# ViT block on one core: stores of turned queries and keys issued by ScalarE, values loaded for two tiles at once, way into the attention loop reordered

## The chip, the cores and the metric

One core of a Trainium2 chip. The metric is the device time of one execution in microseconds, as the median of several runs of one program. Times inside an execution come from one profiled run and count from the start of its span.

## The reference

A vision transformer block on 32 images of 38 tokens (36 patches of 16 x 16 pixels and two class tokens), 256 channels wide.

```python
h = patches @ w.T + b, two class tokens ahead, + pos
x = layernorm(h)
q, k, v = x @ Wq.T, x @ Wk.T, x @ Wv.T        # 16 heads of 16
q, k = layernorm(q) * gq + bq, layernorm(k) * gk + bk   # per head
att = softmax(causal(q @ k.T)) @ v
h = h + att @ Wo.T + bo
z = layernorm(layernorm(h)) * gamma + beta
abel = gelu(z @ abel_w + abel_b)
moe = (top 2 of 8 experts of z, weighted) @ expm(g0) @ expm(g1) @ expm(g2)
gate = sigmoid([abel, moe] @ gc_w + gc_b)
h = h + residual + abel * (1 - gate) + moe * gate
```

## The kernel before

The tokens are cut into 11 tiles of 114 rows: three images of 38 tokens (the last tile holds two images). The program is written by hand, one instruction stream for each engine, with semaphores between them; the order in each stream is the order of the code. Its stages are the patch embedding (TensorE line 1333), queries, keys and values of each tile (lines 1378 and 1383), the attention loop (one step a tile), the gate logits and the routing, the experts (25 slots, lines 1612 and 1621), and the rotation and output at the end. The matrix exponentials of three generators (line 1525) are fitted in between.

The change concerns the attention loop and the way into it. For each tile `t`:

- GpSimd scales the normed queries and keys (`norm`, line 476), TensorE transposes them into a PSUM bank (`turn_qk`, line 1421).
- ScalarE copies them out with gain and bias to one of two staging buffers, `stage(t)` in `patch_sb` (`keep_qk`, lines 628 and 633, three instructions), and raises `stage_set`.
- SyncE stores the staging buffer to one of three slots in DRAM, `qk_rows` (`store_qk`, line 367), and raises `d_stage`; then it loads the slot back in another layout, three loads of queries to `qd_sb` (line 359) and three of keys to `kc_sb` (line 360) (`load_qk`), which raise `d_qk`. A tile's scores need all six.
- Values take a like way: `v_sb` is stored to `v_rows` (line 373) and loaded back three times, each time in two pieces, to one of four places in `vrep_sb` (`load_v`, line 347); GpSimd spreads them (`spread`, line 487).
- TensorE makes the scores (`scores`, a mask at line 1430 and the products at 1433, two halves), VectorE takes the maximum away (`shift`), ScalarE takes the exponential (`exp_half`, line 639), TensorE transposes the probabilities (`turn_probs`, line 1446), ScalarE copies them (`keep_pT`, lines 645 and 647), TensorE multiplies them with the values (`values`, line 1459).

Step `t` of the loop on TensorE is: scores of tile t+1, probabilities of tile t turned, output of tile t-2 (line 1475), values of tile t, attention of tile t-1 turned (line 1357), queries and keys of tile t+4 turned. Tiles 0 to 3 are turned and stored before the loop, between the last products for queries, keys and values. Two places hold a `busy` product (line 1481), whose result nobody reads.

SyncE's loop, the order that the change takes apart:

```python
for t in range(NT - 3):
    if t + RING < NT:
        load_v(t + RING)
    load_qk(t + 3)
    if t + 4 < NT:
        store_qk(t + 4)
```

Each of these functions begins with waits: `load_qk(t)` for the landing of store t (`d_stage`) and for the scores of tile t-3, `store_qk(t)` for the copies (`stage_set`) and for the loads of tile t-3 from the same DRAM slot. SyncE's queue works through them in order.

## Time and profile before

| | us |
|---|---|
| median of 3 runs | 332.23 |
| lowest and highest | 330.74, 335.12 |
| profiled execution | 331.8 |
| its span | 329.6 |
| TensorE busy in the span | 305.2 (93%) |
| mean granted clock of TensorE | 0.969 of full speed |

The span runs from the first to the last recorded instruction; the 2.2 us between it and the execution's time lie around it. Busy time of TensorE counts a matmul at whichever clock it ran, so a stretch at the lower of the two levels (1.2 GHz instead of 2.4, 0.50 in the records) is fully busy and still slow.

### The profile page before, as it was taken

The page shows a single profiled execution, that of the slowest core. Times are in us where ns is not written, and L with a number is a line of the kernel's source. Part 1 is how long each engine was busy: PE and PEld are TensorE (multiplying, and loading weights), DVE is VectorE, ACT ScalarE, POOL GpSimd, SP SyncE. Part 2 cuts the span into 40 slices and gives each one's busy share as a digit, 9 for nine tenths or more (in the row PEclk, how much of TensorE's full clock was granted, in tenths as well). Part 3 has the DMA queues.
Part 4 walks back from the last instruction along what each step waited for, and adds up shares of the span by engine and source line. Part 5 has one row for each costly group of instructions (what it writes and reads, how often), then busy time and mean ns, then how long its engine had stood idle before and what let it go on. Part 6 is the DMA issues. An engine that isn't in the chain of part 4 may idle for free.

```text
span 329.6 us, 5945 instructions
## 1 busy us (share of the span) xinstructions
PE 305.2 (93%) x1792; PEld 257.6 (78%) x1792; DVE 176.2 (53%) x503; ACT 148.2 (45%) x361; POOL 145.0 (44%) x161
## 2 busy tenths in 40 slices
PE   4999999969989798989999899999999999999895
PEld 3887555557877698978788789889998999989773
DVE  0246547554674637778979278768412232222476
ACT  0201455753652514275443675424253465554183
POOL 3001465303864544658002247777773345542261
PEclk9999999997997959799997999999999999999999
DMA  7582615689655665229623356555552366671563
GB/s 242 170 289 84 237 61 171 174 187 199 139 134 125 168 140 129 43 66 415 223 94 94 88 170 188 173 144 154 167 157 88 94 196 204 183 240 48 182 194 94
DMA packets 41301, 52.31 MB, mean 159 GB/s; under 512 B 20816, under 2 KB 33550, under 8 KB 41016
## 3 DMA queue, kind: packets, MB, share of 16 engines
q1 hardware_dynamic: 37720, 44.07, 45.2%
q0 software_dynamic: 2400, 6.56, 6.7%
q10 hardware_dynamic: 1152, 1.32, 1.3%
q8 instruction: 15, 0.25, 0.3%
q14 instruction: 14, 0.11, 0.1%
HBM read 40.86 MB, written 11.07 MB: 158 GB/s over the span
## 4 chain that ended last, share of the span: by engine, by line
PE 66%; DMA 14%; SPq 7%; DVE 7%; ACT 2%; issue 2%; POOL 0%; DVEq 0%; ACTq 0%
PE banks L1612 13%; PE banks L1621 13%; PE banks L1525 11%; DMA qk_rows<-patch_sb 10%; PE banks L1333 8%; PE banks L1378 4%; SPq L359 4%; SPq L360 3%; DVE h_sb L1321 2%; PE banks L1518 2%; PE banks L1383 2%; PE banks L1599 2%; PE banks L1459 2%; PE banks L1433 2%; PE banks L1475 2%
## 5 line engine op out<-in xcount | busy, mean ns | idle before, releaser
L1612 PE MATMUL banks<-qn_sb,w_sb 128*128 128x128 f32 x400 | 49.0, 276 | 0.9 <-issue 0.9
L1612 PEld LDWEIGHTS banks<-qn_sb,w_sb 128*128 128x128 f32 x400 | 46.7, 192 | 1.5 <-issue 1.3
L1621 PE MATMUL banks<-w_sb,sq_sb 128*128 x200 | 47.1, 379 | 0.0
L550 POOL DMA_INDIRECT y_rows<-pT_sb,sidx_sb x25 | 24.9, 996 | 42.6 <-DVE pT_sb L1254 42.0
L544 POOL DMA_INDIRECT qn_sb<-z_rows,gidx_sb x25 | 26.7, 1068 | 37.4 <-DVE gidx_sb L1156 20.6
L1621 PEld LDWEIGHTS banks<-w_sb,sq_sb 128*128 128x128 f32 x200 | 36.7, 190 | 4.3
L723 ACT ACTIVATE qn_sb<-banks,col_sb 128x128 f32<-128x128 f32 x50 | 20.2, 455 | 43.2 <-PE banks L1599 43.2
L734 ACT ACTIVATE sq_sb<-banks,col_sb 128x128 f32<-128x128 f32 x100 | 31.5, 364 | 13.3 <-PE banks L1612 13.0
L1254 DVE TENSOR_TENSOR pT_sb<-banks,p_sb 128x256 f32<-128x256 f32 x25 | 10.6, 424 | 48.3 <-PE banks L1621 45.6
L1333 PE MATMUL banks<-patch_sb,wtok_sb 128*128 128x252 f32 (+1 forms) x120 | 26.9, 386 | 4.2 <-DMA wtok_sb<-in_w_tok 4.2
L1333 PEld LDWEIGHTS banks<-patch_sb,wtok_sb 128*128 128x128 f32 x120 | 22.8, 209 | 7.1 <-DMA wtok_sb<-in_w_tok 4.8
L1459 PEld LDWEIGHTS banks<-vd_sb,pT_sb 114*114 114x114 f32 x132 | 19.4, 189 | 4.5 <-issue 3.3
L1433 PEld LDWEIGHTS banks<-kc_sb,qd_sb 96*114 96x114 f32 x176 | 22.1, 196 | 0.3 <-issue 0.3
L1433 PE MATMUL banks<-kc_sb,qd_sb 96*114 96x76 f32 x176 | 22.3, 276 | 0.0
L498 POOL TENSOR_TENSOR att_sb<-p_sb 114x256 f32<-114x256 f32 x11 | 8.1, 741 | 31.7 <-DVE p_sb L985 31.7
L1459 PE MATMUL banks<-vd_sb,pT_sb 114*114 114x147 f32 x132 | 20.5, 298 | 1.1 <-ACT pT_sb L645 1.1
L1378 PE MATMUL banks<-wqkv_sb,h_sb 128*114 128x512 f32 x44 | 20.7, 592 | 0.0
L961 DVE TENSOR_REDUCE mx_sb<-banks 114x8 f32<-114x304 f32 x22 | 10.3, 469 | 12.0 <-PE banks L1433 11.8
L645 ACT ACTIVATE pT_sb<-banks 114x456 f32<-114x456 f32 x11 | 6.1, 551 | 23.2 <-PE banks L1446 23.2
L487 POOL TENSOR_TENSOR vd_sb<-vrep_sb,con_sb 114x768 f32<-114x768 f32 x11 | 16.2, 1476 | 0.0
L476 POOL TENSOR_TENSOR qn_sb<-qk_sb,wtok_sb 114x512 f32<-114x512 f32 x11 | 11.6, 1058 | 7.9 <-DVE wtok_sb L928 7.2
L1475 PE MATMUL banks<-wo_sb,attT_sb 128*114 128x256 f32 x44 | 14.0, 448 | 0.0
(246 smaller groups left out, 585.1 us busy)
## 6 DMA issues: line engine op xcount, KB each, us to landing
w_sb<-in_w SPq DMA_DIRECT2D x25, 512.0 KB, 3.8
w_sb<-in_w SPq DMA_DIRECT2D x1, 4096.0 KB, 12.8
qk_rows<-patch_sb SPq DMA_DIRECT2D x11, 342.0 KB, 4.2
vrep_sb<-v_rows SPq DMA_DIRECT2D x33, 108.0 KB
kc_sb<-qk_rows SPq DMA_DIRECT2D x33, 76.0 KB, 2.3
patch_sb<-in_patches SPq DMA_DIRECT2D x3, 756.0 KB, 4.5
qk_sb<-y_rows SPq DMA_DIRECT2D x10, 224.0 KB, 4.5
v_rows<-v_sb SPq DMA_DIRECT2D x11, 114.0 KB
```

The lines of the kernel that those rows point to most:

```text
L544: pool.indirect_dma_start(out=xs_sb[:, s * D:(s + 1) * D], out_offset=None, in_=z_dram, in_offset=bass.IndirectOffsetOnAxis(ap=gidx_sb[:, ...
L550: pool.indirect_dma_start(out=y_dram, out_offset=bass.IndirectOffsetOnAxis(ap=sidx_sb[:, j:j + 1], axis=0), in_=ys_sb[:, s * D:(s + 1) * D ...
L723: last = nc.scalar.activation(xsT_sb[:, (2 * s + c) * 128:(2 * s + c + 1) * 128], bank[1][:, c * 128:(c + 1) * 128], ACT.Identity, scale=c ...
L734: last = nc.scalar.activation(hidT_sb[:, s * HID + c * 128:s * HID + (c + 1) * 128], bank[2 + 2 * s + c // 2][:, (c % 2) * 128:(c % 2 + 1) ...
L1333: return nc.tensor.matmul(embed_out(g, c), wtok_sb[:, k * D + c * 128:k * D + (c + 1) * 128], patch_sb[:, at + k * w:at + (k + 1) * w], st ...
L1378: last = nc.tensor.matmul(bank[4 + s][0:T, :], hT(t, k), wqkv_sb[:, k * 3 * D:k * 3 * D + 2 * D], start=(k == 0), stop=(k == 1))
L1433: last = nc.tensor.matmul(bank[4 + hf][0:T, n * 2 * SEQ:(n + 1) * 2 * SEQ], qd_sb[0:96, q0:q0 + T], kc_sb[0:96, k0:k0 + 2 * SEQ], start=Fa ...
L1459: last = nc.tensor.matmul(bank[6 + n // 3][0:T, n % 3 * IPT * VW:(n % 3 * IPT + w) * VW], pT_sb[0:w * SEQ, n * T:(n + 1) * T], vd_sb[0:w * ...
L1475: last = nc.tensor.matmul(bank[3][0:T, 0:D], attT_sb[:, k * T:(k + 1) * T], wo_sb[:, k * D:(k + 1) * D], start=(k == 0), stop=(k == 1))
L1525: last = nc.tensor.matmul(dst[:, m * D:(m + 1) * D], xT[:, k * D + m * 128:k * D + (m + 1) * 128], y[:, k * D:(k + 1) * D], start=(k == 0) ...
L1612: last = nc.tensor.matmul(bank[2 + 2 * s + c // 2][:, (c % 2) * 128:(c % 2 + 1) * 128], w1_sb[:, w0:w0 + 128], xsT_sb[:, (2 * s + k) * 128 ...
L1621: last = nc.tensor.matmul(bank[6 + s][:, 0:D], hidT_sb[:, s * HID + k * 128:s * HID + (k + 1) * 128], w2_sb[:, ds(e * 4 * D + k * D, D)], ...
```

## The change

Three things are changed. ScalarE issues the eleven stores of turned queries and keys, each right behind its own copies (in `keep_qk`), instead of SyncE; for tiles 0 and 1 it issues the three query loads too (`load_q`), while SyncE issues the key loads. SyncE loads the values of two tiles with one set of six transfers (`load_v` for even tiles), with two semaphores instead of four. And the way into the loop is reordered: the copies of tile 3 come after the first exponentials, one `busy` product stands between the scores of tiles 0 and 1 in place of two before and one after them, and the transposes of tile 4 move from the end of step 0 to step 1, behind the scores of tile 2. The load of the transposed generators (`gens_t`) goes behind the loads of tile 3.

```diff
@@ -290,6 +290,18 @@
         def stage(t):
             return stage_sb[:, t % 2 * 2 * QKW:(t % 2 + 1) * 2 * QKW].rearrange("p (h c) -> p h c", h=2)
 
+        def q_block(t, i):
+            s, r = t % QRING, slice(32 * i, 32 * i + 32)
+            rows = qk_dram[s].rearrange("(n r) c -> r n c", r=32)
+            qd = qd_sb[r, s * NH // 2 * T:(s + 1) * NH // 2 * T].rearrange("p (n m) -> p n m", m=T)
+            return qd[:, :, SEQ * i:SEQ * (i + 1)], rows[:, :, SEQ * i:SEQ * (i + 1)]
+
+        def k_block(t, i):
+            s, r = t % QRING, slice(32 * i, 32 * i + 32)
+            rows = qk_dram[s].rearrange("(n r) c -> r n c", r=32)
+            return (kc_sb[r, s * CH:(s + 1) * CH].rearrange("p (n c) -> p n c", c=2 * SEQ),
+                    rows[:, :, T + 2 * SEQ * i:T + 2 * SEQ * (i + 1)])
+
         def att_bank(t):
             return bank[2][:, 0:2 * T] if t >= NT - 2 else bank[1][:, 256:256 + 2 * T]
 
@@ -337,60 +349,47 @@
                 sp.dma_start(lead[1:B, c * 2 * D:(c + 1) * 2 * D], con_sb[1:B, K_LOW:K_LOW + 2 * D]).then_inc(d_lead, 16)
 
             def load_v(t):
-                sp.wait_ge(d_v[t % RING], 16 * (t // RING + 1))
+                end = min(t + 2, NT)
+                for k in range(t, end):
+                    sp.wait_ge(d_v[k % RING], 16 * (k // RING + 1))
                 if t >= RING:
-                    sp.wait_ge(v_spread, t - RING + 1)
-                at = t % RING * IPT * D
-                rows = v_dram[t * T:(t + 1) * T, :].rearrange("(i j) d -> j i d", j=SEQ)
+                    sp.wait_ge(v_spread, t - RING + 2)
+                at, n = t % RING * IPT * D, (end - t) * IPT * D
+                rows = v_dram[t * T:end * T, :].rearrange("(i j) d -> j i d", j=SEQ)
                 for g in range(IPT):
                     for a, b in ((0, 36), (36, SEQ)):
-                        sp.dma_start(vrep_sb[g * SEQ + a:g * SEQ + b, at:at + IPT * D].rearrange("p (i d) -> p i d", d=D),
-                                     rows[a:b]).then_inc(d_vrep[t % RING], 16)
+                        sp.dma_start(vrep_sb[g * SEQ + a:g * SEQ + b, at:at + n].rearrange("p (i d) -> p i d", d=D),
+                                     rows[a:b]).then_inc(d_vrep[t // 2 % 2], 16)
 
             def load_qk(t):
                 sp.wait_ge(d_stage[t % 2], 16 * (t // 2 + 1))
                 if t >= QRING:
                     sp.wait_ge(scored, 2 * (t - QRING + 1))
-                s = t % QRING
-                rows = qk_dram[s].rearrange("(n r) c -> r n c", r=32)
                 for i in range(IPT):
-                    r = slice(32 * i, 32 * i + 32)
-                    qd = qd_sb[r, s * NH // 2 * T:(s + 1) * NH // 2 * T].rearrange("p (n m) -> p n m", m=T)
-                    sp.dma_start(qd[:, :, SEQ * i:SEQ * (i + 1)], rows[:, :, SEQ * i:SEQ * (i + 1)]).then_inc(d_qk[s], 16)
-                    sp.dma_start(kc_sb[r, s * CH:(s + 1) * CH].rearrange("p (n c) -> p n c", c=2 * SEQ),
-                                 rows[:, :, T + 2 * SEQ * i:T + 2 * SEQ * (i + 1)]).then_inc(d_qk[s], 16)
-
-            def store_qk(t):
-                sp.wait_ge(stage_set, t + 1)
-                if t >= QRING:
-                    sp.wait_ge(d_qk[t % QRING], 96 * (t // QRING))
-                sp.dma_start(qk_dram[t % QRING].rearrange("(h p) c -> p h c", h=2), stage(t)).then_inc(d_stage[t % 2], 16)
+                    if t >= 2:
+                        sp.dma_start(*q_block(t, i)).then_inc(d_qk[t % QRING], 16)
+                    sp.dma_start(*k_block(t, i)).then_inc(d_qk[t % QRING], 16)
 
             for t in range(NT):
+                if t == 9:
+                    sp.wait_ge(q_cleared, 3)
+                    load_qk(0)
+                if t == 10:
+                    load_qk(1)
                 sp.wait_ge(v_kept_cr, t + 3)
                 if t >= RING:
                     sp.wait_ge(d_v[t % RING], 16 * (t // RING))
                 sp.dma_start(v_dram[t * T:(t + 1) * T, :], v_sb[0:T, t * D:(t + 1) * D]).then_inc(d_v[t % RING], 16)
-                if 1 <= t <= RING:
-                    load_v(t - 1)
-                if t == 7:
-                    store_qk(0)
-                if t == 8:
-                    store_qk(1)
-                if t == 9:
-                    sp.wait_ge(q_cleared, 3)
-                    load_qk(0)
-                    store_qk(2)
-            load_qk(1)
-            store_qk(3)
+                if t == 2:
+                    load_v(0)
             load_qk(2)
+            load_v(2)
+            load_qk(3)
             sp.dma_start(aT_sb[:, :], gens_t).then_inc(d_gen, 16)
-            for t in range(NT - 3):
-                if t + RING < NT:
-                    load_v(t + RING)
-                load_qk(t + 3)
-                if t + 4 < NT:
-                    store_qk(t + 4)
+            for t in range(4, NT):
+                load_qk(t)
+                if t % 2 == 0:
+                    load_v(t)
             sp.wait_ge(pv_made, NT)
             sp.dma_start(w2_sb[:, :], w2).then_inc(d_exp, 16)
             sp.wait_ge(h1_added_c1, NT + 1)
@@ -479,7 +478,7 @@
                                    ALU.mult).then_inc(qkn_set, 1)
 
             def spread(t):
-                pool.wait_ge(d_vrep[t % RING], 96 * (t // RING + 1))
+                pool.wait_ge(d_vrep[t // 2 % 2], 96 * (t // RING + 1))
                 if t >= 2:
                     pool.wait_ge(pv_made, t - 1)
                 v0, r0 = t % 2 * NH * VW, t % RING * IPT * D
@@ -623,7 +622,7 @@
             root(0)
             def keep_qk(t):
                 act.wait_ge(qk_turned, t + 1)
-                if t >= 2:
+                if t > 2:
                     act.wait_ge(d_stage[t % 2], 16 * (t // 2))
                 nc.scalar.activation(stage(t)[:, :, 0:T], bank[2][:, 0:2 * T].rearrange("p (h m) -> p h m", h=2), ACT.Identity,
                                      scale=col(C_GQ), bias=col(C_BQ))
@@ -632,6 +631,17 @@
                 for a in range(2):
                     last = nc.scalar.activation(dst[:, :, :, a, :], src, ACT.Identity, scale=col(C_GK + a), bias=col(C_BK + a))
                 last.then_inc(stage_set, 1)
+                act.wait_ge(stage_set, t + 1)
+                if t >= QRING:
+                    act.wait_ge(d_qk[t % QRING], 96 * (t // QRING))
+                act.dma_start(qk_dram[t % QRING].rearrange("(h p) c -> p h c", h=2), stage(t)).then_inc(d_stage[t % 2], 16)
+
+            def load_q(t):
+                if t == 0:
+                    act.wait_ge(q_cleared, 3)
+                act.wait_ge(d_stage[t % 2], 16)
+                for i in range(IPT):
+                    act.dma_start(*q_block(t, i)).then_inc(d_qk[t % QRING], 16)
 
             def exp_half(t, s, hf):
                 act.wait_ge(shifted_cr, 2 * t + hf + 3)
@@ -664,13 +674,17 @@
 
             for t in range(EARLY, NT):
                 qkv_step(t, t % 2)
-                if 7 <= t < 10:
+                if 7 <= t < 9:
                     keep_qk(t - 7)
+                if t == 9:
+                    load_q(0)
+                    keep_qk(2)
+            load_q(1)
             root(1)
             nc.scalar.activation(al_sb[:, 78:79], con_sb[:, K_ZERO:K_ZERO + 1], ACT.Exp)
-            keep_qk(3)
             exp_half(0, 0, 0)
             exp_half(0, 0, 1)
+            keep_qk(3)
             attn_tiles(attn_step)
             act.wait_ge(qk_turned, NT)
             nc.scalar.activation(count_sb[0:T, :].rearrange("p (m a) -> p m a", a=2 * NT),
@@ -1483,15 +1497,15 @@
             def attn_step(t, s):
                 if ahead(t, 1):
                     scores(t + 1)
-                if t == 0:
-                    busy(1)
+                if t == 1:
+                    turn_qk(4)
                 turn_probs(t, s)
                 if behind(t, 2):
                     output(t - 2)
                 values(t, s)
                 if behind(t, 1) and ahead(t, 1):
                     turn_att(t - 1, 1 - s)
-                if ahead(t, 4):
+                if t > 0 and ahead(t, 4):
                     turn_qk(t + 4)
 
             pe.wait_ge(h_kept_cr, NT + 2)
@@ -1503,8 +1517,8 @@
             pe.wait_ge(n_part, 1)
             nc.tensor.matmul(bank[7][:, 256:384], con_sb[:, K_ONE:K_ONE + 128], most_sb, start=True, stop=True).then_inc(n_max, 1)
             turn_qk(3)
-            busy(2)
             scores(0)
+            busy(1)
             attn_tiles(attn_step)
             def turn_z(t, s):
                 pe.wait_ge(zrow_set, t + 1)
```

SyncE in the loop, before: `qd_sb` and `kc_sb` are the loads of queries and keys of one tile, `qk_rows` the store of the next, `vrep_sb` the values of a later one.

```order
L360 DMA kc_sb<-qk_rows 32x8x76
L359 DMA qd_sb<-qk_rows 32x8x38
L360 DMA kc_sb<-qk_rows 32x8x76
L367 DMA qk_rows<-patch_sb 128x2x342 [waits d_qk1,stage_set]
L347 DMA vrep_sb<-v_rows 36x3x256 [waits v_spread,d_v1]
L347 DMA vrep_sb<-v_rows 2x3x256
```

And now, from the loads of one tile to those of the next and the values of two tiles (36x6x256 instead of 36x3x256):

```order
L370 DMA qd_sb<-qk_rows 32x8x38
L371 DMA kc_sb<-qk_rows 32x8x76
L370 DMA qd_sb<-qk_rows 32x8x38 [waits scored,d_stage0]
L371 DMA kc_sb<-qk_rows 32x8x76
L370 DMA qd_sb<-qk_rows 32x8x38
L371 DMA kc_sb<-qk_rows 32x8x76
L370 DMA qd_sb<-qk_rows 32x8x38
L371 DMA kc_sb<-qk_rows 32x8x76
L361 DMA vrep_sb<-v_rows 36x6x256 [waits v_spread,d_v3,d_v2]
L361 DMA vrep_sb<-v_rows 2x6x256
```

No store stands between the loads of two tiles any more, and values come behind every second tile.

ScalarE on the way into the loop, before: `qk_sb` and `sq_sb` are the copy and the squares of a tile's queries and keys, `patch_sb` the staging buffer; the rows run from tile 8 to tile 10.

```order
L605 ACTIVATE qk_sb<-banks,r_sb 114x512 [waits qk_made]
L607 ACTIVATE sq_sb<-banks,r_sb 114x512 [waits ss_set_cr]
L628 ACTIVATE patch_sb<-banks,col_sb 128x2x114 [waits qk_turned]
L633 ACTIVATE patch_sb<-banks,col_sb 128x2x3x38 x2
L605 ACTIVATE qk_sb<-banks,r_sb 114x512 [waits qk_made]
L607 ACTIVATE sq_sb<-banks,r_sb 114x512 [waits ss_set_cr]
L628 ACTIVATE patch_sb<-banks,col_sb 128x2x114 [waits d_stage0,qk_turned]
L633 ACTIVATE patch_sb<-banks,col_sb 128x2x3x38 x2
L605 ACTIVATE qk_sb<-banks,r_sb 114x512 [waits qk_made]
L607 ACTIVATE sq_sb<-banks,r_sb 114x512 [waits ss_set_cr]
```

And now, from tile 9 on:

```order
L604 ACTIVATE qk_sb<-banks,r_sb 114x512 [waits qk_made]
L606 ACTIVATE sq_sb<-banks,r_sb 114x512 [waits ss_set_cr]
L644 DMA qd_sb<-qk_rows 32x8x38 [waits d_stage0,q_cleared]
L644 DMA qd_sb<-qk_rows 32x8x38 x2
L627 ACTIVATE patch_sb<-banks,col_sb 128x2x114 [waits qk_turned]
L632 ACTIVATE patch_sb<-banks,col_sb 128x2x3x38 x2
L637 DMA qk_rows<-patch_sb 128x2x342 [waits stage_set]
L604 ACTIVATE qk_sb<-banks,r_sb 114x512 [waits qk_made]
L606 ACTIVATE sq_sb<-banks,r_sb 114x512 [waits ss_set_cr]
L644 DMA qd_sb<-qk_rows 32x8x38 [waits d_stage1]
L644 DMA qd_sb<-qk_rows 32x8x38 x2
```

The query loads of tile 0, the store of tile 2 and then the query loads of tile 1 have come in between, the first and the last with a wait for a store's landing; the copy and squares of tile 10 stand behind the first two.

TensorE from the end of step 0 into step 1, before (`qn_sb`: queries and keys turned; `kc_sb,qd_sb`: scores; `p_sb`: probabilities turned):

```order
L1421 MATMUL banks<-con_sb,qn_sb 128x114 x4
L1430 MATMUL banks<-maskb_sb,idb_sb 114x304
L1433 MATMUL banks<-kc_sb,qd_sb 114x76 x4
L1430 MATMUL banks<-maskb_sb,idb_sb 114x304
L1433 MATMUL banks<-kc_sb,qd_sb 114x76 x4
L1446 MATMUL banks<-con_sb,p_sb 114x114 x5
```

And now:

```order
L1444 MATMUL banks<-maskb_sb,idb_sb 114x304
L1447 MATMUL banks<-kc_sb,qd_sb 114x76 x4
L1444 MATMUL banks<-maskb_sb,idb_sb 114x304
L1447 MATMUL banks<-kc_sb,qd_sb 114x76 x4
L1435 MATMUL banks<-con_sb,qn_sb 128x114 x4
L1460 MATMUL banks<-con_sb,p_sb 114x114 x5
```

The transposes of tile 4 have moved from ahead of the scores of tile 2 to behind them, ahead of tile 1's probabilities.

## Rows read from the trace of the kernel before

**Rows 1.** Page, chain that ended last: shares by engine, then by line.

```profile
PE 66%; DMA 14%; SPq 7%; DVE 7%; ACT 2%; issue 2%; POOL 0%; DVEq 0%; ACTq 0%
PE banks L1612 13%; PE banks L1621 13%; PE banks L1525 11%; DMA qk_rows<-patch_sb 10%; PE banks L1333 8%; PE banks L1378 4%; SPq L359 4%; SPq L360 3%; DVE h_sb L1321 2%; PE banks L1518 2%; PE banks L1383 2%; PE banks L1599 2%; PE banks L1459 2%; PE banks L1433 2%; PE banks L1475 2%
```

**Rows 2.** Windows, all engines: one step, a slow step, the loop.

```profile
core 0: us, PE busy (x) PEld busy (x) DVE busy (x) ACT busy (x) POOL busy (x), PEclk, DMA share, GB/s
...
86.57:92.14 5.57, 5.57 (x49) 5.20 (x47) 4.17 (x11) 3.26 (x9) 3.91 (x4) 1.00 0.61 144
...
115.33:124.25 8.92, 8.92 (x47) 8.23 (x47) 3.24 (x9) 1.72 (x6) 3.45 (x4) 0.62 0.62 144
...
86.57:137.41 50.84, 45.68 (x316) 41.22 (x315) 29.68 (x84) 21.23 (x53) 27.59 (x27) 0.87 0.54 127
```

**Rows 3.** Waits of the engines, 86 to 138 us: total, times, longest.

```profile
PE banks L1430 <- DMA kc_sb<-qk_rows: 5.2, 4, 1.8
```

**Rows 4.** Timeline of TensorE: start, us, instruction, idle before and its releaser.

```profile
97.31 0.55 PE L1421 MATMUL banks<-con_sb,qn_sb 114*128 114x114 f32 x4
99.63 0.34 PE L1430 MATMUL banks<-maskb_sb,idb_sb 114*114 114x304 bf16 x1 [1.77 <-DMA kc_sb<-qk_rows]
```

**Rows 5.** Waits of SyncE's queue, 86 to 138 us.

```profile
SPq L359 <- DMA qk_rows<-patch_sb: 13.2, 7, 3.0
```

**Rows 6.** Timeline of SyncE's queue, loop.

```profile
89.98 0.40 SPq L367 DMA_DIRECT2D qk_rows<-patch_sb  x1
90.48 2.11 SPq L347 DMA_DIRECT2D vrep_sb<-v_rows  x6
95.00 0.31 SPq L359 DMA_DIRECT2D qd_sb<-qk_rows  x1
...
97.32 0.45 SPq L360 DMA_DIRECT2D kc_sb<-qk_rows  x1
97.87 0.40 SPq L367 DMA_DIRECT2D qk_rows<-patch_sb  x1
...
106.30 0.40 SPq L367 DMA_DIRECT2D qk_rows<-patch_sb  x1
```

**Rows 7.** Timeline of ScalarE, loop.

```profile
94.53 0.55 ACT L645 ACTIVATE pT_sb<-banks 114x456 f32<-114x456 f32 x1 [0.78 <-PE banks L1446]
...
98.35 0.96 ACT L633 ACTIVATE patch_sb<-banks,col_sb 128x228 f32<-128x228 f32 x2
```

**Rows 8.** Line 367, the store: issue times (ns) and landings.

```profile
L367 SPq DMA_DIRECT2D qk_rows<-patch_sb x11: 377/397/453, 58.3 to 128.8; - x11
...
DMA to landing us min/median/max: 3.8/4.2/5.6
```

**Rows 9.** Line 360, loads of keys: landings.

```profile
DMA to landing us min/median/max: 2.1/2.3/6.1
```

**Rows 10.** Timeline of ScalarE, way in.

```profile
60.32 0.97 ACT L633 ACTIVATE patch_sb<-banks,col_sb 128x228 f32<-128x228 f32 x2
...
62.19 0.68 ACT L607 ACTIVATE sq_sb<-banks,r_sb 114x512 f32<-114x512 f32 x1
...
65.92 0.70 ACT L607 ACTIVATE sq_sb<-banks,r_sb 114x512 f32<-114x512 f32 x1
67.69 0.39 ACT L619 ACTIVATE w_sb<-ss_sb 114x224 f32<-114x224 f32 x1 [1.06 <-DVE ss_sb L915]
...
69.39 0.20 ACT L670 ACTIVATE al_sb<-con_sb 128x1 f32<-128x1 f32 x1
...
72.21 0.46 ACT L639 ACTIVATE p_sb<-p_sb 114x304 f32<-114x304 f32 x1 [0.43 <-DVE p_sb L963]
```

**Rows 11.** Chain that ended last: the first store.

```profile
58.34 5.63 DMA qk_rows<-patch_sb
```

**Rows 12.** Timeline of TensorE, way in.

```profile
73.21 0.34 PE L1430 MATMUL banks<-maskb_sb,idb_sb 114*114 114x304 bf16 x1 [2.11 <-DMA kc_sb<-qk_rows]
...
77.42 0.96 PE L1446 MATMUL banks<-con_sb,p_sb 114*114 114x114 f32 x6
```

2 lines of the change are left out of this document (1 added, 1 removed).

## Prediction

> **What bounds the kernel now.** I read the chain that ended last first. TensorE holds 66% of it, which is no surprise, but 14% are transfers and 7% SyncE's queue, and by line the largest of these is the store of turned queries and keys, 10% of the span [rows 1]. It belongs to the attention loop and the way into it, so I read the loop by stretches, each from the scores of one tile to the scores of the next. The reader is to see that a step can take 5.57 us, with TensorE busy all the time at granted clock 1.00, and that from the scores of tile 3 (86.57) to those of tile 10 (137.41) seven steps take 50.84, or 7.26 each, at a mean clock of 0.87 [rows 2]. Seven at 5.57 would be 39.0. The missing 11.8 us have two parts. TensorE waits four times for keys to land, 5.2 us in all [rows 3], as in [rows 4], where the transposes of 97.31 are followed only at 99.63 by the next scores. After some of these waits the granted clock goes to its lower level, and a step that has no wait inside takes 8.92 us, at 0.62 [rows 2].
>
> Then SyncE's own queue, because it issues all of these transfers. In every step it waits for the store to land, seven times, 13.2 us [rows 5]. One turn of it reads: store issued at 89.98, six loads of values from 90.48, and at 95.00, once the store has landed, the first of six loads of queries and keys, the last at 97.32; the next store follows at 97.87 [rows 6]. That is 7.9 us, and the order is strict: the store of the next tile stands behind the loads of this one. ScalarE is far ahead of it: its copies of tile 7, turned at 97.31, end at 99.31 [rows 7], and their store is issued at 106.30 [rows 6]. So SyncE's queue sets the step, not data and not TensorE.
>
> **The change, loop.** (1) Eleven stores go from SyncE to ScalarE, behind the copies. The store no longer waits for the loads of the tile before, and SyncE holds only loads. What binds a tile now is one path: transposes start, 2.00 us to the end of ScalarE's copies (97.31 to 98.35 + 0.96) [rows 4, 7]; store to landing 4.2, the median [rows 8]; first to last load issued 2.32 (95.00 to 97.32) [rows 6]; last load to landing 2.3 [rows 9]. With 0.1 of gaps that is 10.9. The transposes of tile t+4 start 5.17 us after the scores of tile t+1 (92.14 to 97.31) [rows 2, 4], and its scores come three steps after those. So three steps last at least 5.17 + 10.9 = 16.1, or 5.36 each, just under TensorE's 5.57. The cover is thin: 0.2 us a step.
>
> (2) What the trace of before doesn't show is stores and loads of two queues in flight together; there a store went first and its queue held only value loads behind it. Lower end: nothing is added, 5.57 a step. Upper end: every store takes the longest seen, 5.6, and every last load 6.1 (the longest, in the crowded stretch ahead of the loop) [rows 8, 9]: 16.1 + 1.4 + 3.8 = 21.3, or 7.1 a step. The DMA engines were busy 0.54 of the loop [rows 2]; the same work in 6 us a step would be 0.54 x 7.26 / 6 = 0.65. I take one us more for the store and one for the loads, near the medians because two thirds busy leaves room: 18.1 / 3 = 6.02 a step. Seven make 42.2 against 50.84, so **-8.7 us** (between -11.8 and -1.2).
>
> (3) ScalarE pays an issue per store, 0.40 by the same instruction on SyncE [rows 8], some 0.45 with gaps. It stands ahead of the copy of the next probabilities, where ScalarE idled 0.78 in each step for TensorE [rows 7]. That idle hides it, with 0.3 to spare; without the cover it would be 7 x 0.45 = 3.2 us. The added wait for its own copies costs their drain alone.
>
> (4) Values for two tiles at once: 33 issue pairs become 18, with the same bytes. Those issues cost SyncE 2.11 us a step, beneath a store's landing [rows 6], so by themselves they free nothing. Now one tile's queries and keys in two stand behind them: per two steps SyncE holds 2 x 2.9 + 2.1, some 8 of 12.0 us. Hidden, cost 0. A group twice as long ahead of a load in the same queue may delay it; that is part of the us added to the loads.
>
> **The change, way in.** On ScalarE the copies of tile 1 end at 61.29; a store (0.45) and the step with the last but one squares, which ended at 62.87, now end at about 63.2 [rows 10]. The store of tile 0 has landed at 58.34 + 4.2 = 62.5 (before it took 5.63 [rows 11], behind value loads in its queue that are no longer there). ScalarE then issues three query loads, 3 x 0.45, to 64.5; copies 1.4 (2.00 less the 0.55 of the transposes [rows 4]), to 65.9; store, 66.4; the last copy and squares 1.3, 67.7 (before 66.62 [rows 10]); three query loads, 69.0; root, table load and its dummy 1.9 (67.69 to 69.59), 70.9; two exponentials 0.46 each, 71.8 (before 72.67) [rows 10]; copies of tile 3, 73.2; store and landing, 77.4; loads 2.32 + 2.3, so tile 3 can be scored at 82.0. TensorE waits about 1.1 us more for the last squares. In return the queries of tile 1 are issued while SyncE issues its keys, and the last of them, issued at 68.6, lands at about 71.0 (2.3, as the keys' loads take [rows 9]). Before, TensorE waited 2.11 and started these scores at 73.21, then ran a filler, and turned the probabilities of tile 0 at 77.42 [rows 12]. Now scores 71.0 to 72.6 and the turn at 72.6: 4.8 earlier.
>
> One piece goes back. The transposes of tile 4 stand ahead of the turn of tile 1's probabilities, and ScalarE copies and stores them before it copies the probabilities: 1.4 + 0.45 + 0.55 [rows 7], less some 0.7 that the turn itself takes (estimated below the 0.96 of [rows 12], which began at the lower clock). That is 1.7 of waiting on TensorE. Scores of tile 3: 86.57 - 4.8 + 1.7 = 83.5, against 82.0 by the transfers, which leaves these 1.5 for contention. **-3.1 us** (bounds: -4.8 without that wait; +1.4 if stores and loads take their longest, 82.0 + 0.8 + 1.4 + 3.8 = 88.0).
>
> **Sum.** -8.7 - 3.1 = -11.8 on the profiled execution's 331.8 (span 329.6): **320.0 us**. Extremes 315.2 and 332.0. The median shown, 332.23, lies 0.4 above that execution. What follows the loop starts from the loop's end, so the gain is passed on whole: the large weight load for the experts is started by the last attention values, and moves along.
>
> **Rivals.** A: the store slows down as it leaves the queue. In its favour: stores took 3.8 to 5.6 even first in their queue [rows 8]. Against: the DMA engines are only half busy [rows 2]. Only issue time would be saved, 7 x 0.45 = 3.2 in the loop and the three query issues, 1.4, on the way in: 331.8 - 4.6 = 327.2. The Trainium skill ("DMA: Bandwidth & Descriptors", section "Issuing engines are not separate DMA queues") says so as a rule: transfers started by ScalarE and SyncE run on the same 16 engines and interleave, so a second issuer saves its issue time alone, usually little beside the transfer. By that rule this rival is the result; the trace speaks against it here, since the place of the store in SyncE's order costs 13.2 us of waiting [rows 5].
>
> B, the slower side: TensorE loses its clock in every step. Now four waits, of up to 1.8 us, are bunched [rows 3]; a transfer path just longer than TensorE's work puts a short wait into each of seven steps. A step at the lower clock took 8.92 [rows 2], 2.9 above the 6.02 of my sum. If all seven do, 7 x (8.92 - 7.26) - 3.1 = +8.5, 340.3. It is slower than before if more than about 0.58 of the steps fall: (50.84 + 3.1 - 42.2) / (7 x 2.9). Against: at 5.36 the path is shorter than the work.
>
> C, the way in fails: ScalarE's queue now holds the last squares behind landings and issues, TensorE idles over 2 us before the first scores, and tile 3 comes at +1.4 instead of -3.1. With the loop's -8.7: 324.5.
>
> **How the numbers follow.** A measurement of this kernel can tell about 2%, 6.6 us, from no change: faster below 325.2, slower above 338.4. Forecast 0.66, with its own range 315 to 325; A 0.17; C 0.10; B 0.07. Faster takes the forecast and four tenths of C, 0.70; slower B, 0.07; within 2% the rest, 0.23. Range 314.5 to 328.5: below, loop and way in at their best; above, A with a us to spare; B and part of C stay out.
>
> **What would show it.** Right: stores in ScalarE's queue at most 0.2 us after their copies; SyncE's wait for stores no longer the longest; stores landing in about 5 us; seven steps in 42 us at a clock above 0.9; scores of tile 3 near 83.5. Wrong: landings over 6 us (A); granted clock under 0.8 over the loop (B); scores of tile 1 later than 73 (C); or ScalarE's probability copies late behind its stores.

## The result, and the profile after

| | us |
|---|---|
| changed kernel, median of 20 (lowest, highest) | 328.37 (324.21, 333.83) |
| kernel before, median of 20 beside it | 330.97 (328.32, 335.21) |
| ratio, with its 95% interval | 0.988 (0.9843 to 0.9916) |
| profiled execution of the changed kernel (its span) | 326.35 (324.2) |

The kernel is 1.2% faster, about a third of the gain forecast with 320.0. Ratios here leave disturbed runs out and medians don't, so the two can differ by up to 0.8%; the text says which it uses.

The profiled execution is 5.45 us shorter than the one of before, which is more than the medians differ by, and the reason will matter: one execution shows one draw of TensorE's clock. First the chain that ended last, after, by engine and by line:

```profile
PE 70%; DMA 12%; DVE 7%; ACT 4%; SPq 4%; issue 2%; ACTq 1%; POOL 0%; DVEq 0%
PE banks L1626 13%; PE banks L1635 13%; PE banks L1539 10%; PE banks L1347 8%; DMA qk_rows<-patch_sb 5%; DMA kc_sb<-qk_rows 4%; PE banks L1392 4%; PE banks L1489 2%; PE banks L1447 2%; PE banks L1473 2%; PE banks L1532 2%; DVE h_sb L1335 2%; PE banks L1397 2%; PE banks L1613 2%; SPq L370 1%
```

Against [rows 1] the store fell from 10% of the chain to 5% and SyncE's queue from 7% to 4%. The loads of keys are there now with 4%: the path from store to keys still ends last in places. Where, the windows show, after, of the way in from the scores of tile 0 to those of tile 3, of the seven steps, of two of these, and of the rest:

```profile
core 0: us, PE busy (x) PEld busy (x) DVE busy (x) ACT busy (x) POOL busy (x), PEclk, DMA share, GB/s
67.71:84.58 16.87, 12.62 (x104) 10.84 (x103) 9.34 (x23) 8.66 (x20) 7.28 (x9) 1.00 0.82 176
84.58:132.25 47.67, 42.17 (x316) 38.27 (x315) 29.64 (x82) 21.23 (x53) 25.72 (x27) 0.93 0.66 156
100.03:107.32 7.29, 7.29 (x47) 6.58 (x48) 3.15 (x9) 1.73 (x6) 3.62 (x4) 0.77 0.67 170
107.32:112.88 5.56, 5.56 (x48) 5.19 (x47) 4.17 (x11) 3.26 (x9) 3.90 (x4) 1.00 0.46 118
132.25:324.20 191.95, 182.61 (x1122) 160.47 (x1120) 106.67 (x317) 94.76 (x244) 91.50 (x97) 0.99 0.50 157
```

Tile 3 is scored at 84.58 (before 86.57), a gain of 2.0. The seven steps take 47.67 (before 50.84 [rows 2]), a gain of 3.2. Behind the loop 191.95 remain, where 329.6 - 137.41 = 192.2 remained, so the gain is passed on.

The seven steps can be split. In one of the kernels below they ran at clock 1.00, with TensorE busy for 38.83 us (its row stands there). So before: 38.8 of work, 45.68 - 38.8 = 6.9 lost to the lower clock, 5.2 waiting. After: 38.8, 42.17 - 38.83 = 3.3, and 5.5 waiting. So the loop's 3.2 us are 3.5 less lost clock and 0.3 more waiting. The waits for keys didn't shrink at all. There are three in place of four [rows 3], each longer, by the waits of TensorE, after, 86 to 150 us:

```profile
PE banks L1444 <- DMA kc_sb<-qk_rows: 5.5, 3, 2.5
```

They stand in TensorE's timeline, after, with two places of the way in ahead of them (start, us, instruction, idle before and its releaser):

```profile
67.02 0.46 PE L1518 MATMUL banks<-pT_sb,con_sb 128*128 128x128 f32 x2 [1.67 <-issue]
...
82.20 1.81 PE L1473 MATMUL banks<-vd_sb,pT_sb 114*114 114x147 f32 x12 [2.07 <-POOL vd_sb L486]
...
92.85 0.34 PE L1444 MATMUL banks<-maskb_sb,idb_sb 114*114 114x304 bf16 x1 [2.53 <-DMA kc_sb<-qk_rows]
...
100.03 0.34 PE L1444 MATMUL banks<-maskb_sb,idb_sb 114*114 114x304 bf16 x1 [1.40 <-DMA kc_sb<-qk_rows]
...
120.18 0.34 PE L1444 MATMUL banks<-maskb_sb,idb_sb 114*114 114x304 bf16 x1 [1.56 <-DMA kc_sb<-qk_rows]
```

The last three are the scores of tiles 4, 5 and 8. What made each late is in SyncE's timeline, after:

```profile
80.41 0.44 SPq L388 DMA_DIRECT2D wqkv_sb<-in_gens_t  x1
88.14 0.30 SPq L370 DMA_DIRECT2D qd_sb<-qk_rows  x1
...
90.46 0.45 SPq L371 DMA_DIRECT2D kc_sb<-qk_rows  x1
91.02 2.11 SPq L361 DMA_DIRECT2D vrep_sb<-v_rows  x6
93.23 0.31 SPq L370 DMA_DIRECT2D qd_sb<-qk_rows  x1
...
95.67 0.45 SPq L371 DMA_DIRECT2D kc_sb<-qk_rows  x1
...
115.30 0.53 SPq L371 DMA_DIRECT2D kc_sb<-qk_rows  x1
115.94 2.06 SPq L361 DMA_DIRECT2D vrep_sb<-v_rows  x6
```

and in the transfers of the chain that ended last, after:

```profile
81.02 7.11 DMA qk_rows<-patch_sb
...
95.67 4.32 DMA kc_sb<-qk_rows
...
115.30 4.84 DMA kc_sb<-qk_rows
```

Tile 4: its store, issued at 81.02, took 7.11 us, beside the generators' load of 80.41; SyncE stood for it until 88.14. Tile 5: the six loads of values for two tiles, 2.11 us of issues at 91.02, stand between the loads of tile 4 and those of tile 5, which follow them at once; the last key load went out at 95.67 and took 4.32, to 99.99, and the scores start at 100.03. Tile 8: a last key load that took 4.84, with the next group of values issued 0.6 us behind it.

ScalarE, after:

```profile
80.03 0.97 ACT L632 ACTIVATE patch_sb<-banks,col_sb 128x228 f32<-128x228 f32 x2
81.02 0.38 ACTq L637 DMA_DIRECT2D qk_rows<-patch_sb  x1
...
86.97 0.55 ACT L655 ACTIVATE pT_sb<-banks 114x456 f32<-114x456 f32 x1 [0.78 <-PE banks L1460]
```

The store goes out 0.02 us after its copies, and the idle ahead of the copy of probabilities is the same 0.78 as before [rows 7]: the issue is hidden. Landings of stores and of key loads, after (two answers, by line):

```profile
L637 ACTq DMA_DIRECT2D qk_rows<-patch_sb x11: 366/382/403, 58.3 to 120.1; - x11
...
DMA to landing us min/median/max: 3.5/4.9/7.1
...
DMA to landing us min/median/max: 2.1/2.5/4.8
```

The medians grew by 0.7 and 0.2 [rows 8, 9], but the tails are what the scores wait for. SyncE's waits, after, 86 to 150 us:

```profile
SPq L370 <- DMA qk_rows<-patch_sb: 20.1, 6, 7.2
```

That is more than before [rows 5], and no sign of a loss by itself: with the stores gone, SyncE arrives early and stands ahead of the loads.

### The profile page after: what moved, and what is told of

It is laid out like the page before. It is cut to its first block, busy times and chain, and to the rows that moved or that the text cites. A ratio compares the mean times of both kernels' runs of the same rounds, so it can differ in the third digit from the quotient of the medians.

```text
span 324.2 us, 5906 instructions
## 1 busy us (share of the span) xinstructions
PE 298.3 (92%) x1788; PEld 253.1 (78%) x1788; DVE 177.1 (55%) x503; ACT 148.3 (46%) x361; POOL 145.1 (45%) x161
## 4 chain that ended last, share of the span: by engine, by line
PE 70%; DMA 12%; DVE 7%; ACT 4%; SPq 4%; issue 2%; ACTq 1%; POOL 0%; DVEq 0%
PE banks L1626 13%; PE banks L1635 13%; PE banks L1539 10%; PE banks L1347 8%; DMA qk_rows<-patch_sb 5%; DMA kc_sb<-qk_rows 4%; PE banks L1392 4%; PE banks L1489 2%; PE banks L1447 2%; PE banks L1473 2%; PE banks L1532 2%; DVE h_sb L1335 2%; PE banks L1397 2%; PE banks L1613 2%; SPq L370 1%
## 5 line engine op out<-in xcount | busy, mean ns | idle before, releaser
L1447 PE MATMUL banks<-kc_sb,qd_sb 96*114 96x76 f32 x176 | 20.1, 259 | 0.0
L1447 PEld LDWEIGHTS banks<-kc_sb,qd_sb 96*114 96x114 f32 x176 | 19.9, 180 | 0.0
L598 ACT ACTIVATE h_sb<-banks 114x256 f32<-114x256 f32 x11 | 3.8, 382 | 20.8 <-PE banks L1380 20.8
```

What stands on the lines that cost most here:

```text
L1447: last = nc.tensor.matmul(bank[4 + hf][0:T, n * 2 * SEQ:(n + 1) * 2 * SEQ], qd_sb[0:96, q0:q0 + T], kc_sb[0:96, k0:k0 + 2 * SEQ], start=Fa ...
```

## The experiments

**One part at a time.** The first set took the two suspects for the late keys, the pairs of values and the generators' load, out of the changed kernel, singly and together, and put the store alone into the kernel before.

`e1_one_tile_values`: the changed kernel with values loaded one tile at a time (and a semaphore for each place again).

```diff
-                end = min(t + 2, NT)
+                end = t + 1
...
-                if t % 2 == 0:
-                    load_v(t)
+                load_v(t)
```

> The changed kernel, but SyncE loads values one tile at a time again (six transfers per tile, behind each tile's queries and keys). Theory 1, bursts: the last key loads of tiles 5 and 8 landed in 4.3 and 4.8 us because a value group of two tiles stood beside them; with single groups they land in 3 us or less, the waits of 1.4 and 1.6 us before those scores go, and the seven steps from the scores of tile 3 to those of tile 10 take about 44 us instead of 47.7: some 3 us faster than the changed kernel, ratio to the kernel before about 0.98. Theory 2, sharing: a store and loads in flight together slow each other whatever the group; landings stay at 4.9 (store) and 2.5 (last keys) and the seven steps stay within 1.5 us of 47.7.

Measured: 324.08 us (median of 6), ratio 0.9787 (0.9706 to 0.9869). The median is 4.3 us below the changed kernel's; by ratios the two intervals overlap a little. The seven steps missed the 44 us expected, as the profiled execution spent much of the loop at the lower clock: 49.33 us, by the windows 38.8 of work, 6.6 of lost clock, 3.9 of waiting. Tiles 5 and 8 have no wait any more, but tiles 7 and 9 have one (1.06 and 1.50).

```profile
82.12:131.45 49.33, 45.44 (x317) 41.55 (x315) 29.82 (x84) 21.23 (x53) 27.55 (x27) 0.86 0.61 150
```

`e2_gens_late`: the changed kernel with the generators' load behind the loop's loads.

```diff
-            sp.dma_start(aT_sb[:, :], gens_t).then_inc(d_gen, 16)
             for t in range(4, NT):
                 load_qk(t)
                 if t % 2 == 0:
                     load_v(t)
+            sp.dma_start(aT_sb[:, :], gens_t).then_inc(d_gen, 16)
```

> The changed kernel, but the load of the transposed generators (768 KB) goes behind the last loads of the loop instead of behind those of tile 3. Theory 1, bursts: the store of tile 4, issued 0.6 us after that load, took 7.1 us to land and made TensorE wait 2.5 us for tile 4; without it this store lands in under 5 us and the scores of tile 4 come 2 to 2.5 us earlier after those of tile 3; the time falls by 1.5 to 3 us against the changed kernel, ratio to the kernel before about 0.98. Theory 2, sharing: the store of tile 4 still takes over 6 us since the loads of tile 3 and the values are beside it; no change beyond 1 us.

Measured: 327.65 (12), ratio 0.9954 (0.9896 to 1.0011): no gain over the changed kernel. The longest store fell from 7.1 to 5.6 us, and tile 4 still waited 1.92 for its keys. So the 7.11 made up at most a part of that wait, and without it the path of tile 4 is still late. Tile 5 doesn't wait here at all, although the same six loads stand between the loads of tiles 4 and 5. The windows of its profiled execution give the floor used above, the seven steps at clock 1.00:

```profile
82.77:126.02 43.25, 38.83 (x316) 35.58 (x315) 29.54 (x84) 21.19 (x53) 26.59 (x27) 1.00 0.70 162
```

`e3_both`: both edits.

> The changed kernel with both: values one tile at a time and the generators' load behind the loop's last loads. Theory 1: the seven steps take 41 to 43 us, no wait for keys over 1 us, ratio to the kernel before 0.965 to 0.975. Theory 2: the seven steps stay above 46 us, ratio about 0.985.

Measured: 326.04 (6), ratio 0.98 (0.971 to 0.9889); waits for keys 2.1 us, the longest store 4.8, the seven steps 45.77 us, more than the 41 to 43 expected. Not better than e1: the generators' place is worth nothing that shows. From e2 it differs by the pairs alone, 0.98 against 0.9954, with intervals that don't overlap: the pairs cost time in the changed kernel, at least with the generators late.

`e4_store_alone`: the kernel before with the eleven stores moved to ScalarE and nothing else.

```diff
-            def store_qk(t):
...
-                if t + 4 < NT:
-                    store_qk(t + 4)
...
                 last.then_inc(stage_set, 1)
+                act.wait_ge(stage_set, t + 1)
+                if t >= QRING:
+                    act.wait_ge(d_qk[t % QRING], 96 * (t // QRING))
+                act.dma_start(qk_dram[t % QRING].rearrange("(h p) c -> p h c", h=2), stage(t)).then_inc(d_stage[t % 2], 16)
```

> The kernel before with one part of the change alone: ScalarE issues the stores of turned queries and keys; values, way in and generators' load as before. My step for the loop (stores out of SyncE's order) says that most of the loop's gain is here: seven steps in 44 to 46 us instead of 50.8, the way in about as before (scores of tile 3 at 86 to 87), ratio 0.98 to 0.985. Theory 2: only the issue time is saved, seven steps at about 48, ratio 0.99 to 0.995.

Measured: 323.24 (6), ratio 0.9841 (0.9774 to 0.9909). One part of the change does at least as well as the whole. Its loop, by the windows, and its waits there:

```profile
86.47:130.62 44.15, 40.50 (x316) 36.93 (x315) 29.53 (x84) 21.20 (x53) 26.51 (x27) 0.96 0.61 144
```

```profile
PE banks L1420 <- DMA kc_sb<-qk_rows: 3.6, 3, 1.9
```

44.15 is 38.8 of work, 1.7 of lost clock and 3.6 of waiting. Against the kernel before that is 5.2 less lost clock and 1.5 less waiting: most of what the store gives here comes through the clock. It is not one lucky draw, as the mean granted clock was 0.983 to 0.989 in all six executions, and 0.968 over the 17 of the kernel before beside them.

**The other direction.** `e5_store_back`: the changed kernel, with SyncE storing tiles 4 to 10 again, each behind the loads of the tile before it.

```diff
+            store_qk(4)
             for t in range(4, NT):
                 load_qk(t)
+                if t + 1 < NT:
+                    store_qk(t + 1)
                 if t % 2 == 0:
                     load_v(t)
...
+                if t >= 4:
+                    return
```

> The changed kernel with its first part undone in the loop: SyncE issues the stores of tiles 4 to 10 again, each behind the loads of the tile before. Theory 1 (the store's place in SyncE's order sets the step, as predicted): seven steps 3 to 5 us longer than in the changed kernel in waiting alone, stores issued 4 us and more after their copies, ratio to the kernel before 0.995 to 1.005. Theory 2 (only issue time): within 1.5 us of the changed kernel, ratio 0.985 to 0.993.

Measured: 334.33 (12), ratio 0.9993 (0.9915 to 1.0071): by time, the gain of the changed kernel is gone, as the first theory expected. The profile does not show that the store's place took it. Its seven steps took 48.63 us with 3.4 of waiting for keys, less than the changed kernel's 5.5, where 3 to 5 more were expected. In this execution the way in failed (looked at below) and tile 3 came late, so the stores of tiles 4 to 7 still went out at most 0.6 us behind their copies. Then SyncE fell behind, up to tile 10, whose copies and store were:

```profile
127.38 0.97 ACT L640 ACTIVATE patch_sb<-banks,col_sb 128x228 f32<-128x228 f32 x2
134.73 0.40 SPq L376 DMA_DIRECT2D qk_rows<-patch_sb  x1
```

That is 6.4 us late. So the store's place does hold SyncE's queue back, but what e5 lost by it and what by the way in stays unseparated.

`e6_no_values`: e3 without the loads of values for tiles 4 to 10 (their output rows are made from other values).

```diff
             for t in range(4, NT):
                 load_qk(t)
-                load_v(t)
```

> As e3_both (one tile at a time, generators late), and the loads of values of tiles 4 to 10 are left out, so that GpSimd spreads the values of tiles 0 to 3 again: these output rows are computed from other values. Nothing but stores and loads of queries and keys is then under way in the loop. Theory 1 (value traffic beside them is what lengthens stores and loads): no wait for keys over 0.5 us from tile 4 on, last key loads land in 2.1 to 2.5 us, seven steps 38 to 40 us where the clock holds. Theory 2 (stores and loads slow each other): stores still land in 4.5 to 5 us, last key loads in 2.5 or more, two or three waits of about 1 us stay.

Measured: 325.08 (4), ratio 0.9693 (0.9573 to 0.9814); 1.7 us of waits for keys, against 2.1 in e3, the longest 0.9 where 0.5 at most was expected. The intervals overlap: what values loaded one at a time still cost does not show. Tile 3 came late in both profiles (95.32 and, in e3, 88.46), which gives the loads a head start, so these two waits say little of the loop.

`e11_store_pairs` and `e12_store_gens_late` add one part each to e4, to price it without the reordered way in: values in pairs behind every second tile's loads, and the generators late. Of e11, the loop:

```diff
...
-            for t in range(NT - 3):
-                if t + RING < NT:
-                    load_v(t + RING)
-                load_qk(t + 3)
+            load_qk(3)
+            for t in range(4, NT):
+                load_qk(t)
+                if t % 2 == 0:
+                    load_v(t)
```

> As e4_store_alone (the kernel before with the stores on ScalarE), and values loaded for two tiles at once behind the loads of every second tile; way in and generators as before. If the pairs cost what e1_one_tile_values gained by undoing them (0.9% of the time against the changed kernel): ratio 0.990 to 0.995, key loads behind or ahead of a pair landing in 4 us and more. If they cost nothing, as predicted: 0.982 to 0.986.

> As e4_store_alone, and the generators' load behind the loop's last loads. In e4 this load stood ahead of the values and the loads of tile 3; in the changed kernel it stood beside the store of tile 4, which took 7.1 us. Theory 1, bursts: the wait for tile 4 (1.9 us in e4) falls below 1 us, ratio 0.975 to 0.982. Theory 2: it is the path from the transposes of tile 4 that sets this wait, generators or not: ratio as e4, 0.984.

Measured: e11 328.71 (12), ratio 0.9975 (0.9945 to 1.0006); e12 325.80 (12), ratio 0.9839 (0.9788 to 0.9891). The generators change nothing that shows (tile 4 still waits 1.82 us in e12); the pairs undo nearly all that the store had gained, and the intervals of e11 and e12 are apart. Landings of stores and key loads of e4:

```profile
DMA to landing us min/median/max: 3.7/4.0/5.6
...
DMA to landing us min/median/max: 2.1/3.1/5.7
```

and of e11:

```profile
DMA to landing us min/median/max: 3.8/5.3/7.3
...
DMA to landing us min/median/max: 2.1/3.7/5.2
```

The stores' median is 1.3 us longer than in e4, but only 0.6 longer than in e12 (4.7); the key loads' is 0.6 and 0.4 longer (3.3 in e12). The loops of e12 and e11, by the windows:

```profile
85.63:131.31 45.68, 41.96 (x316) 38.27 (x315) 29.60 (x82) 21.19 (x53) 25.68 (x27) 0.93 0.62 143
90.61:136.84 46.23, 41.95 (x317) 38.43 (x315) 29.80 (x82) 21.20 (x53) 25.71 (x27) 0.93 0.67 148
```

Both have 3.1 of lost clock, and 3.7 and 4.3 of waiting: the loops differ by 0.55 us. The rest of the difference lies ahead of them. Tile 3 is scored at 85.63 in e12 (86.47 in e4) and at 90.61 in e11, whose ScalarE and TensorE show why:

```profile
64.80 0.54 ACT L617 ACTIVATE patch_sb<-banks,col_sb 128x228 f32<-128x228 f32 x1 [2.69 <-DMA qk_rows<-patch_sb]
68.01 0.46 PE L1497 MATMUL banks<-pT_sb,con_sb 128*128 128x128 f32 x2 [3.57 <-issue]
```

The store of tile 0 took 7.3 us; ScalarE stood 2.69 us for its landing (0.90 in e12), TensorE idled 3.57 (1.78 in e12), and its clock was 0.50 from 70 to 80. So in these two profiles the pairs cost on the way in, and hardly in the loop.

**The way in.** `e8_way_in_alone`: the kernel before with the way in reordered (queries of tiles 0 and 1 issued by ScalarE, the copies of tile 3 behind the exponentials, fillers and transposes as in the change), stores and values as before.

```diff
-                if 7 <= t < 10:
+                if 7 <= t < 9:
                     keep_qk(t - 7)
+                if t == 9:
+                    load_q(0)
+                    keep_qk(2)
+            load_q(1)
             root(1)
             nc.scalar.activation(al_sb[:, 78:79], con_sb[:, K_ZERO:K_ZERO + 1], ACT.Exp)
-            keep_qk(3)
             exp_half(0, 0, 0)
             exp_half(0, 0, 1)
+            keep_qk(3)
...
```

> The kernel before with the reordered way in alone: ScalarE issues the query loads of tiles 0 and 1, copies of tile 3 behind the first exponentials, one filler instead of three, transposes of tile 4 behind the scores of tile 2; stores and values as before. By the prediction the scores of tile 3 come 2 to 4 us earlier (83 to 84.5) but SyncE's order still sets the loop, so most of this is lost by tile 5 or 6: ratio 0.99 to 1.0. If the way in is what the changed kernel gains by (its scores of tile 3 were 2.0 us earlier), ratio about 0.988.

Measured: 335.05 (12), ratio 1.0128 (1.0083 to 1.0173): slower than the kernel before. ScalarE's timeline on its way in:

```profile
61.95 0.68 ACT L613 ACTIVATE sq_sb<-banks,r_sb 114x512 f32<-114x512 f32 x1
66.48 1.37 ACTq L647 DMA_DIRECT2D qd_sb<-qk_rows  x3
67.96 0.54 ACT L634 ACTIVATE patch_sb<-banks,col_sb 128x228 f32<-128x228 f32 x1 [5.33 <-issue]
```

ScalarE stands for the landing of tile 0's store, which SyncE issued at 58.8 behind six value loads and which took 7.6 us, the longest of this kernel; the copies of tile 2 and the last squares are behind it. TensorE:

```profile
70.62 0.77 PE L1521 MATMUL banks<-pT_sb,con_sb 128*128 128x128 f32 x2 [5.46 <-issue]
...
83.83 0.34 PE L1447 MATMUL banks<-maskb_sb,idb_sb 114*114 114x304 bf16 x1 [1.46 <-DMA kc_sb<-qk_rows]
```

It stood idle 5.46 us, and these products already took 0.77, where they take 0.46 in the changed kernel. The granted clock was at its lower level (0.50, 1.2 GHz) from 70 to 75, 0.96 from 80 to 85, and after the further wait of 1.46 us at 83.83 at 0.50 again from 85 to 100; the windows of e8:

```profile
85.00:90.00 5.00, 4.11 (x21) 3.71 (x21) 1.90 (x4) 2.35 (x7) 3.04 (x3) 0.50 0.95 194
90.00:95.00 5.00, 5.00 (x23) 4.60 (x23) 1.52 (x5) 1.47 (x5) 0.34 (x1) 0.50 0.67 171
```

Tile 3 is scored at 94.08. The same happened to e5 by another accident, in ScalarE's timeline there:

```profile
61.52 2.71 ACTq L654 DMA_DIRECT2D qd_sb<-qk_rows  x2
64.26 0.47 ACTq L654 DMA_DIRECT2D qd_sb<-qk_rows  x1
65.11 0.54 ACT L635 ACTIVATE patch_sb<-banks,col_sb 128x228 f32<-128x228 f32 x1 [2.43 <-issue]
```

The store had landed in time, but one issue took 2.32 us (0.49 is the median of the six). TensorE idled 3.4 us, its clock was at 0.50 from 70 to 100, and tile 3 came at 94.29. The profiles of e6 and e3 have such an issue among the same loads too: 2.2 us with 3.3 of idle time, and 1.66 with 2.75.

`e9_way_in_filled`: the changed kernel with two products each, whose results nobody reads, at two idle places of the way in. `e10_both_filled`: the same on e3.

```diff
+            def fill(n):
+                for k in range(n):
+                    nc.tensor.matmul(bank[3][:, :], ident, con_sb[:, K_ID:K_ID + 512], start=True, stop=True)
...
                 turn_probs(t, s)
+                if t == 1:
+                    fill(2)
...
+            fill(2)
             pe.wait_ge(v_kept_cr, NT + 2)
```

> The changed kernel with TensorE's two longest idle places of the way in filled by products that nobody reads: two ahead of the wait for the last squares (idle 1.67 us) and two ahead of the values of tile 1 (idle 2.07 us). Theory C, clock: the way in alone made the kernel 1.3% slower at a mean granted clock of 0.949, since TensorE waits there in four places and its clock falls; with these filled the mean granted clock of the executions rises from 0.967 to 0.98 or more, and the time falls by 2 to 4 us against the changed kernel: ratio to the kernel before 0.975 to 0.982. Theory W, work: the way in costs by its added waits alone; filling them changes nothing: ratio 0.985 to 0.992, mean clock about 0.967.

> As e3_both (values one tile at a time, generators late) with the same fillers. Theory C: mean granted clock 0.985 or more, scores of tile 3 at 82 to 83 and seven steps of 41 to 44 us, ratio to the kernel before 0.965 to 0.972. Theory W: as e3_both, 0.98.

Measured: e9 328.59 (12), ratio 0.9908 (0.9861 to 0.9955); e10 326.98 (6), ratio 0.9808 (0.9717 to 0.9899). Both times are what the second theory, work, expected. The mean granted clock of e9's executions rose as the first had it (0.978, against 0.967 of the changed kernel's), but the time didn't fall. Its profile shows tile 3 at 86.73, behind a wait of 1.91 us for keys that the changed kernel's doesn't have. Filling these places is no remedy.

**The clock in the loop.** `e7_filler`: the changed kernel with a product of 512 columns, whose result nobody reads, ahead of the scores of tiles 4 to 9, where TensorE waits.

```diff
             def scores(t):
+                if 4 <= t <= 9:
+                    pe.wait_ge(shifted_cr, 2 * t + 1)
+                    nc.tensor.matmul(bank[4][:, :], ident, con_sb[:, K_ID:K_ID + 512], start=True, stop=True)
```

> The changed kernel with one 512-column product that nobody reads ahead of the scores of tiles 4 to 9 (0.87 us each, 5.2 us of added work, into a bank that the scores overwrite). Theory C, clock: the changed kernel still waits as long as the kernel before, so its clock falls as often (mean granted clock of 20 executions 0.967 in both); with the waits half filled the mean granted clock rises to 0.98 or more and the added work is paid back: ratio 0.98 to 0.988, no slower than the changed kernel. If the clock has little to do with it, the time rises by the part of the 5.2 us that falls outside waits, some 2.5 to 3 us: ratio about 0.995.

Measured: 326.68 (6), ratio 0.9763 (0.9671 to 0.9856). TensorE's busy time in the seven steps rose by 6.0 us over the changed kernel's (42.17 to 48.16, clock 0.93 and 0.92), by its windows:

```profile
84.81:134.32 49.51, 48.16 (x328) 41.13 (x327) 29.10 (x84) 21.06 (x52) 26.65 (x27) 0.92 0.69 141
```

Yet the seven steps took only 1.8 us more, as most of the filler lay in the waits; the profiled execution was 0.55 us longer, the median 1.7 lower. The intervals of the two kernels' ratios overlap by little: that the filler makes it faster is likely and not shown.

## Why the prediction was wrong

**The direction, the place and the mechanism of (1) were right.** The store's place in SyncE's order held the loop back. Moved alone, it made the ratio 0.9841 (e4) and 0.9839 (e12); taken back, the time was that of the kernel before, though there the way in failed too (e5). In the profiles the loop of e4 is 50.84 - 44.15 = 6.7 us shorter than before, by medians e4 is 331.02 - 323.24 = 7.8 under the kernel before. The forecast had -8.7 for the loop; the changed kernel's loop brought -3.2. Stores went out 0.02 us behind the copies, the issue was hidden (3), and the store's median landing, 4.9, was the "about 5" of the prediction. One of its signs did not come: SyncE's wait for stores is still its longest. It told nothing, as SyncE with the stores gone simply arrives early.

**The step that failed first is (4), "Hidden, cost 0".** The prediction asked whether SyncE has time for the grouped issues in two steps together, and it has. That a group twice as long may delay a load behind it was named too, but got no price of its own, only a share of the one us added to the loads. Price: e11 against e12, 328.71 - 325.80 = 2.9 us; the changed kernel against e1, 328.37 - 324.08 = 4.3; e11 against e4, 5.5 (the last two from separate groups of executions). So 3 to 5.5 us, on a term that stood at zero. That the pairs cost is shown twice with intervals that are apart (e11 and e12, e2 and e3). How they do it is shown in part: with pairs TensorE waits longer for keys in the loop (5.5 us against 3.9 in e1, 4.4 in e2 against 2.1 in e3, 4.3 in e11 against 3.7 in e12), and in e11 a store beside them took 7.3 us on the way in. In the changed kernel's profile tile 5 is the case, at 95.67 + 4.32: its loads went out right behind a group, whose issues had lain beneath a store's landing before [rows 6]. But in e2 the same group stands there and tile 5 doesn't wait, so whether the order of the issues or the bytes in flight is to blame stays open.

**The second is the size of (2).** I added one us to the store and one to the loads and spread them evenly, 6.02 a step. What came is uneven: steps of 5.56 without a wait beside steps of 7.3 and 8.27, and landings of 7.11, 4.32 and 4.84 that met the critical tiles. Even e4, without pairs, waits 3.6 us for keys in the loop, so "5.36 each, just under TensorE's 5.57" was too short for the path: three steps had a cover of 0.6 us, and the key loads' median alone was 3.1 there instead of 2.3.

**The third is the way in, -3.1.** In the profiled execution nearly every stage was met: scores of tile 1 at 71.35 (71.0 said), the wait of tile 1 on TensorE 2.07 (1.7 said; the row names GpSimd, but in e1 the same wait of 2.07 names ScalarE's copy of the probabilities, which stands behind the store of 81.02), tile 3 at 84.58 (83.5 said). But this is what the order gives when ScalarE is let through at once. It puts the last squares, which TensorE needs next, behind a landing and four issues of ScalarE. Where one of these is late, rival C happens, and it is dearer than I priced it: not +1.4 but 94.08 - 86.57 = +7.5 at tile 3 in e8, since the idle time also costs the clock. What the reordered way in is worth is not settled. By medians it is -0.3 us with pairs (e11 to the changed kernel), +0.8 without (e4 to e1, in which the generators' place differs as well), and +2.2 alone (332.90 to 335.05). By ratios it is a gain with pairs (0.9975 to 0.988, intervals apart), a smaller one without (0.9841 to 0.9787, intervals overlapping), and a loss alone (1.0128). And e11 is no clean partner, as its own way in, in the old order, was held up too. The new order also needs the early store: in e8 the store stands behind value loads, in the changed kernel not.

**The sum, by medians:** stores -7.8 (e4) or -5.7 (e12), pairs +2.9 to +5.5, way in about 0: between -4.9 and -0.2. The -2.6 measured lies within, but the differences share kernels, so this is no test of its own.

**The clock.** Rival B didn't come as priced, with every step at the lower level. The profiled execution has 3.3 us of lost clock in the loop, before 6.9. But over all 20 executions of the changed kernel the mean granted clock was 0.967, no higher than the kernel before had (0.967, 0.968 and 0.971 over the 23, 17 and 29 executions beside e5, e1 and e11). The time follows it broadly: 324.21 us at a mean of 0.983, 333.83 at 0.933, which is 1.9 us per 0.01. Of the 5.45 us between the two profiled executions, 3.5 are less lost clock in the loop, which one execution each can't tell from the draw; 0.3 went the other way, as waiting.

**Rival A** gives a time, 327.2, that is near the result, but not the cause. Saving the issue time of the loop's seven stores alone was worth 7 x 0.45 = 3.2 us, or a ratio of 0.9905; e12, with only the store moved and the generators late, has its whole interval below that (0.9788 to 0.9891). Counted for all eleven stores it would be 4.95 us, or 0.985, which the times alone don't exclude. SyncE's queue speaks against it: the store of tile 7 went out 7.0 us behind its copies before (99.31 to 106.30 [rows 6, 7]), far more than its issue takes. Nor did the store slow down by leaving the queue: in e4 its median landing is 4.0, before 4.2. The Trainium skill ("DMA: Bandwidth & Descriptors", section "Issuing engines are not separate DMA queues") says that a second issuer saves only the time to start a transfer, usually small, and that all transfers interleave on the same engines. Its second half no run here tests by itself: the stores' median was 4.9 after and 5.3 in e11, but 4.0 in e4. Its first half is too little for this kernel, where the place in one engine's order carried waits with it.

**What stays open:** what tile 4's wait consists of once the generators' load is gone (1.92 in e2), what e5 lost by the store's place alone, and how often the way in fails in executions that left no profile (of the ten profiles with the reordered way in, tile 3 came at 94 or later in e5, e6 and e8, and at 88.46 in e3; in the others between 82.12 and 86.73). The best of these kernels are e4 and e1, with ratios of 0.9841 and 0.9787; their intervals overlap, and which is better is not settled.

## What to carry to other kernels

Moving a transfer to another issuer pays where its place in a queue carries a wait, and then that move alone may be the whole gain; each further part should be timed without the others. Grouping loads saves issues, but look at which load stands next in the queue and what is in flight beside it, in the loop and ahead of it, not at whether the queue has time on average. A reordering that puts the bounding engine's next input behind a landing should be priced by the case in which that landing is late, the clock included.
